# Tokens-on-partitions q, k and v, block-wise loading of x and a compact scan state in a two-layer attention and state-space kernel

## The edit

x of the first sample is loaded ahead of the weights, and that of every further sample block by block: once a block of the result is stored, its place takes the same block of the next sample, whose statistics are made in the scan (the last two blocks at its end). x gets a fifth sample of zeros, so the last sample does the same. LayerNorm's centring and GroupNorm's scale are one 96x96 matrix, made for each sample; the normalized copy of x is gone, and attention's ReLU reads x with scale and bias. The LayerNorm and BatchNorm weights are folded into one 96x128 matrix, and q, k and v come out of one matmul with tokens on partitions, so the variance is one value per partition. q and k are biased and split in three bf16 parts in that form, turned by matmuls with the identity, and the first block's maxima follow three steps behind in the same pipeline of 8 steps plus 3. The scan state, block-diagonal 128x128 per pair of heads before, is 128x64, and its product with C is two 64x64 matmuls where it was one 128x128. The fixed lists of the scan are in another order, and one of three meetings is gone.

```diff
-        state = shaped(take(NT * P), NT, P)
-        st_dec = shaped(take(HP * P), HP, P)
+        state = shaped(take(NT * HD), NT, HD)
+        st_dec = shaped(take(HP * HD), HP, HD)
...
+            src = x.rearrange("b (t p) l -> (b t) p l", p=P)
+            for t in range(CT):
+                sp.dma_start(xs_[:, t, :], src[t]).then_inc(s[f"x_loaded{t}"], 16)
...
-                sp.wait_ge(s["stored"], ONE + b * (16 * CT * NB))
-                own(sp)
-                for t in range(CT):
-                    src = x.rearrange("b (t p) l -> (b t) p l", p=P)
-                    sp.dma_start(xs_[:, t, :], src[b * CT + t]).then_inc(s[f"x_loaded{t}"], 16)
-                for dst, src in ((w_qkv, wqkv), (w_proj, wproj)):
-                    sp.dma_start(dst, src[:]).then_inc(s["attw_loaded"], 16)
+                sp.dma_start(w_proj, wproj[:]).then_inc(s["attw_loaded"], 16)
...
+                def reload(G, i, half):
+
+                    sp.wait_ge(s["stored"], ONE + 16 * CT * (G + 1))
+                    own(sp)
+                    for m in range(CT):
+                        sp.dma_start(xs_[:, m, bass.ds(i * TB, TB)],
+                                     src[(b + 1) * CT + m, :, bass.ds(i * TB, TB)]).then_inc(s[f"x_block{half}"], 16)
...
-                with sp.Fori(1, NB - 1) as i:
+                for i in range(1, NB - 1):
                     G = sp.snap(b * NB + i)
                     repeat_c(sp.snap(G + 1))
-                    store(sp.snap(G - 1), sp.snap(i - 1))
+                    store(sp.snap(G - 1), i - 1)
+                    reload(sp.snap(G - 1), i - 1, (i - 1) % 2)
                 for i in (NB - 2, NB - 1):
-                    store(b * NB + i, i)
+                    store(sp.snap(b * NB + i), i)
+                    reload(sp.snap(b * NB + i), i, i % 2)
...
+        def centre_pe(pe, b, u):
+
+            pe.wait_ge(s["xsq_ready"], ONE + NB * b + u)
+            nc.tensor.matmul(ps[0:PD, 0, :], cen_w[:], xs_[0:PD, 0, u * TB:(u + 1) * TB], start=True, stop=True)\
+                .then_inc(s["cen_mm"], 1)
+
+        def xvar_pe(pe, b, u):
+
+            pe.wait_ge(s["xsq_ready"], ONE + NB * b + u + 1)
+            pe.wait_ge(s["std_ready"], ONE + NB * b + u)
+            for c in range(NC):
+                mm = nc.tensor.matmul(ps[:, 6, c:c + 1], sq[0:PD, u % 2, c * P:(c + 1) * P], mean96, start=True,
+                                      stop=True)
+            mm.then_inc(s["xvar_mm"], 1)
+
+        def qkv_pe(pe, b, u):
+
+            pe.wait_ge(s["tok_ready"], ONE + NB * b + max(u - 1, 0))
+            for c in range(NC):
+                mm = nc.tensor.matmul(ps[:, 2 + u % 2, c * P:(c + 1) * P], xc[0:PD, u % 2, c * P:(c + 1) * P], w_all[:],
+                                      start=True, stop=True)
+            mm.then_inc(s["qkv_mm"], 1)
+
+        def turn_qk_pe(pe, b, u):
+
+            pe.wait_ge(s["split_done"], ONE + NB * b + u + 1)
+            pe.wait_ge(s["qk_stacked"], ONE + NB * b + u)
+            for w in range(2):
+                for c in range(NC):
+                    mm = nc.tensor.matmul(ps[0:QR, 4 + w, c * P:(c + 1) * P], qk_p[:, u % 2, c, w * QR:(w + 1) * QR],
+                                          kb[:, B_ID:B_ID + P], start=True, stop=True)
+            mm.then_inc(s["qk_turned"], 1)
+
+        MAX0 = (1, 7)
...
+        def first_max_pe(pe, b, u, half):
+
+            pe.wait_ge(s["qk_stacked"], ONE + NB * b + u + 1)
+            for mt in (2 * half, 2 * half + 1):
+                n = NC * u + mt
+                pe.wait_ge(s["max_read"], ONE + NB * NC * NB * b + max(n - 1, 0))
+                nc.tensor.matmul(ps[:, MAX0[n % 2], :], q_st[0:QR, mt * P:(mt + 1) * P],
+                                 k_st[0:QR, u * TB:(u + 1) * TB], start=True, stop=True).then_inc(s["max_scores"], 1)
...
-        PE_AT = ("a0 s e0 x m1 e1 e2 Z0",
-                 "a1 e0 y d x w e1 e2 Z1",
-                 "a6 s e0 y e1 a2 x e2 w a3 Z2 Z3",
...
+        PE_AT = ("s e0 a0 x e1 m1 e2 a1 Z0",
+                 "e0 x y d e1 w e2 Z1 a6",
+                 "s x e0 y e1 a2 e2 a3 w Z2 Z3",
...
-                nc.tensor.matmul(y[t], state[:, HP * hf + t, :], c_dec[:, d, t, :], start=(t == 0), stop=False,
-                                 skip_group_check=True)
+                for par in range(2):
+                    rr = slice(64 * par, 64 * par + 64)
+                    nc.tensor.matmul(y[t][rr, :], state[rr, HP * hf + t, :], c_dec[rr, d, t, :], start=(t == 0),
+                                     stop=False, skip_group_check=True)
...
+                pe.wait_ge(s["ab_ready"], ONE + 2 * b + 1)
+                nc.tensor.matmul(ps[0:PD, 6, 0:1], cen, gn_ab[0:PD, 0, 1:2], start=True, stop=True)\
+                    .then_inc(s["cen_bias"], 1)
+                pe.wait_ge(s["cen_ready"], ONE + b + 1)
+                pe.wait_ge(s["cen_b_ready"], ONE + b + 1)
+                centre_pe(pe, b, 0)
+                for k in range(NB + 3):
+                    if k < NB:
+                        xvar_pe(pe, b, k)
+                        qkv_pe(pe, b, k)
+                    if k + 1 < NB:
+                        centre_pe(pe, b, k + 1)
+                    if k >= 3:
+                        first_max_pe(pe, b, k - 3, 0)
+                    if 0 <= k - 2 < NB:
+                        turn_qk_pe(pe, b, k - 2)
+                    if k >= 3:
+                        first_max_pe(pe, b, k - 3, 1)
                 turn_pe(pe, b * NB, b * NB)
...
+        def xc_act(act, b, u):
+
+            act.wait_ge(s["cen_mm"], ONE + NB * b + u + 1)
+            act.wait_ge(s["qkv_mm"], ONE + NB * b + max(u - 1, 0))
+            nc.scalar.activation(xc[0:PD, u % 2, :], ps[0:PD, 0, :], ACT.Identity, bias=cen_b[:])\
+                .then_inc(s["xc_ready"], 1)
+            act.wait_ge(s["xvar_mm"], ONE + NB * b + max(u - 1, 0))
+            nc.scalar.activation(sq[0:PD, u % 2, :], ps[0:PD, 0, :], ACT.Square, bias=cen_b[:])\
+                .then_inc(s["xsq_ready"], 1)
+
+        def std_act(act, b, u):
+
+            act.wait_ge(s["xvar_mm"], ONE + NB * b + u + 1)
+            nc.scalar.activation(std[:, u, :], ps[:, 6, 0:NC], ACT.Sqrt, bias=eps()).then_inc(s["std_ready"], 1)
+
+        def high_act(act, b, u):
+
+            d = u % 2
+            act.wait_ge(s["qk_biased"], ONE + NB * b + u + 1)
+            act.wait_ge(s["qk_turned"], ONE + NB * b + max(u - 1, 0))
+            q, k = (qk_p[:, d, :, w * QR:(w + 1) * QR].rearrange("p c (g e) -> p c g e", g=QG) for w in range(2))
+            f = [qk_f[:, d, :, w * QK:(w + 1) * QK].unsqueeze(2).broadcast_to([P, NC, 3, QK]) for w in range(2)]
+            nc.scalar.copy(q[:, :, 0:3, :], f[0])
+            nc.scalar.copy(k[:, :, 1:6:2, :], f[1]).then_inc(s["high_ready"], 1)
+
+        def stack_act(act, b, u):
+
...
+                            for m in range(CT):
+                                r = slice(PD, P) if m == 0 else slice(0, P)
+                                nc.scalar.activation(cat[r, m, :], xs_[r, m, blk], ACT.Relu, bias=gn_ab[r, m, 1:2],
+                                                     scale=gn_ab[r, m, 0:1]).then_inc(s["skip_relu"], 1)
...
+        def bias_pool(pool, b, u):
+
+            d = u % 2
+            pool.wait_ge(s["tok_ready"], ONE + NB * b + u + 1)
+            pool.wait_ge(s["high_ready"], ONE + NB * b + max(u - 1, 0))
+            nc.gpsimd.tensor_tensor(qk_f[:, d, :, :], tok[:, d, :, PD:P],
+                                    b_row[:, PD:P].unsqueeze(1).broadcast_to([P, NC, 2 * QK]), ALU.add)\
+                .then_inc(s["qk_biased"], 1)
+            nc.gpsimd.tensor_tensor(v_t[:, u * NC:(u + 1) * NC, 0:PD], tok[:, d, :, 0:PD],
+                                    b_row[:, 0:PD].unsqueeze(1).broadcast_to([P, NC, PD]), ALU.add)\
...
+            pool.wait_ge(s["high_ready"], ONE + NB * b + u + 1)
+            step(nc.gpsimd.tensor_tensor(r, f, both(1), ALU.subtract))
+            step.join()
+            own(pool)
+            rest = [r[:, :, w, :].unsqueeze(2).broadcast_to([P, NC, 2, QK]) for w in range(2)]
+            step(nc.gpsimd.tensor_copy(q[:, :, 3:5, :], rest[0]))
+            step(nc.gpsimd.tensor_copy(k[:, :, 2:5:2, :], rest[1]))
+            step.join()
+            nc.gpsimd.tensor_tensor(at(0, 5), r[:, :, 0, :], at(0, 4), ALU.subtract)
+            nc.gpsimd.tensor_tensor(at(1, 0), r[:, :, 1, :], at(1, 4), ALU.subtract).then_inc(s["split_done"], 1)
...
+        def tok_dve(dve, b, u):
+
+            dve.wait_ge(s["std_ready"], ONE + NB * b + u + 1)
+            V.reciprocal(rstd[:, u, :], std[:, u, :]).then_inc(s["rstd_ready"], 1)
+            dve.wait_ge(s["rstd_ready"], ONE + NB * b + u + 1)
+            dve.wait_ge(s["qkv_mm"], ONE + NB * b + u + 1)
+            dve.wait_ge(s["v_biased"], ONE + NB * b + max(u - 1, 0))
+            V.tensor_tensor(tok[:, u % 2, :, :], shaped(ps[:, 2 + u % 2, :], NC, P),
```

(188 more changed lines are left out.)

226 lines of the change are left out of this document (47 added, 179 removed), and 35 rows, old and new, of tables (ACT_AT, DVE_AT, PE_AT).

## What the kernel has to compute

```python
x = x + attention(group_norm(x)); x = x + ssd(group_norm(x))
# attention
xn = layer_norm(x[:, :96]) * ln_w + ln_b
q, k, v = split(bn1(w_qkv @ xn), 16, 16, 96)
out = v @ softmax(q^T k / 4)^T
y = bn2(w_proj @ relu(concat(out, x[:, 96:])))
# ssd
z, xBC, dt = split(in_proj @ x); xBC = silu(conv3x3(xBC)); dt = softplus(dt + bias)
h_t = exp(dt_t A) h_(t-1) + dt_t B_t x_t;  y_t = C_t h_t + D x_t      # 12 heads of 64, state 64
out = out_proj @ (((layer_norm(y) * norm_w + norm_b) * z)
```

## The kernel as it stood

| what | value |
|---|---|
| time, median of 3 runs | 5820.68 us (5820.56 to 5820.87) |
| profiled execution: own time, span | 5821.12 us, 5819.3 us |
| busy share of the span | PE 86%, DVE 65%, ACT 47%, POOL 31% |
| granted PE clock, mean | 0.906 of full |
| chain that ended last | PE 67%, DVE 16%, issue 9%, ACT 5%, POOL 2%, DMA 1% |
| L1447, DVE, one maximum over 128x512 | 0.687 us, x1024 |
| L1764, DVE, statistics of one 128x512 block of x, first sample | 14.34 us for 24 |

### Profiler output for the unedited kernel

How to read it: one execution, slowest core, us unless ns; L and a number is a source line. 1 busy time by engine, 2 the same in 40 slices (tenths; PEclk the granted TensorE clock), 3 DMA queues, 4 the chain that set the end, 5 groups by cost and what they waited for, 6 DMA issues and landing times.

```text
span 5819.3 us, 72802 instructions
## 1 busy us (share of the span) xinstructions
PE 4984.2 (86%) x18904; PEld 2364.3 (41%) x18904; DVE 3798.5 (65%) x6321; ACT 2726.8 (47%) x4698; POOL 1786.8 (31%) x1976
## 2 busy tenths in 40 slices
PE   4899789998499978999849997899984999789998
PEld 1343444444133344444413334444441333444444
DVE  5554578784655467878465546887846554678784
ACT  3344455553334445555333444555533344455553
POOL 0000255454000025555300003554530000355553
PEclk8899789999689979999968997999996999799999
DMA  2000000000100000000010000000001000000000
GB/s 80 1 0 0 3 10 7 14 8 13 72 1 0 0 2 10 7 14 8 15 70 1 0 0 2 10 7 14 8 17 68 1 0 0 3 10 7 14 8 19
DMA packets 23206, 76.21 MB, mean 13 GB/s; under 512 B 3280, under 2 KB 3792, under 8 KB 20816
## 3 DMA queue, kind: packets, MB, share of 16 engines
q1 hardware_dynamic: 22992, 73.75, 3.6%
HBM read 40.19 MB, written 25.17 MB: 11 GB/s over the span
## 4 chain that ended last, share of the span: by engine, by line
PE 67%; DVE 16%; issue 9%; ACT 5%; POOL 2%; DMA 1%; DVEq 0%; ACTq 0%; SPq 0%; POOLq 0%
PE ps L448 15%; PE ps L611 9%; PE ps L598 7%; PE ps L533 6%; PE ps L421 4%; PE ps L395 4%; PE ps L432 4%; PE ps L695 2%; DVE ps L1516 2%; DVE arena L1438 2%; PE ps L690 2%; PE ps L541 2%; PE ps L369 1%; PE ps L708 1%; DVE arena L1649 1%
## 5 line engine op out<-in xcount | busy, mean ns | idle before, releaser
L448 PE MATMUL ps<-arena 128*97 128x512 f32 x2048 | 1058.7, 600 | 31.3 <-ACT arena L1120 31.3
L1120 ACT ACTIVATE arena<-ps 128x512 f32<-128x512 f32 x1024 | 606.8, 596 | 834.2 <-PE ps L432 831.9
L1516 DVE SCALAR_TENSOR_TENSOR ps<-arena,vec,ps 128x512 f32<-128x512 f32 x1344 | 922.0, 749 | 70.1 <-ACT ps L1023 60.7
L1447 DVE TENSOR_REDUCE maxes<-ps 128x1 f32<-128x512 f32 x1024 | 674.5, 687 | 436.7 <-PE ps L395 429.2
L1346 POOL TENSOR_TENSOR x_sample<-x_sample,arena 128x512 f32 x96 | 121.6, 1267 | 2092.8 <-ACT arena L1111 2092.8
L845 ACT ACTIVATE arena<-ps 128x384 f32<-128x384 f32 x768 | 371.4, 484 | 659.8 <-PE ps L664 490.6
L533 PE MATMUL ps<-x_sample,w_in 128*128 (+2 forms) x1344 | 646.0, 620 | 1.8 <-ACT arena L1009 1.8
L598 PE MATMUL ps<-x_sample,w_in 128*128 (+1 forms) x1152 | 555.4, 624 | 17.7 <-DVEq L1653 15.9
L611 PE MATMUL ps<-arena,w_out 128*128 128x512 f32 x1152 | 525.6, 607 | 22.3 <-DVE arena L1865 22.3
L1274 POOL TENSOR_TENSOR arena<-arena 128x384 f32<-128x384 f32 x256 | 292.9, 1144 | 787.0 <-ACT arena L845 787.0
L448 PEld LDWEIGHTS ps<-arena 128*97 128x97 f32 x2048 | 326.8, 165 | 351.0 <-ACT arena L1120 146.3
(11 more groups left out here) (192 smaller groups left out, 7735.7 us busy)
## 6 DMA issues: line engine op xcount, KB each, us to landing
x_sample<-x SPq DMA_DIRECT2D x12, 2048.0 KB, 13.5
out<-x_sample SPq DMA_DIRECT2D x96, 256.0 KB, 2.0
w_in<-win SPq DMA_DIRECT2D x4, 2496.0 KB, 23.9
arena<-arena SPq DMA_DIRECT2D x64, 128.0 KB, 2.3
arena<-wproj SPq DMA_DIRECT2D x4, 576.0 KB, 18.5
w_out<-wout SPq DMA_DIRECT2D x1, 1152.0 KB, 7.7
kf<-consts SPq DMA_DIRECT2D x1, 618.5 KB, 3.7
arena<-wqkv SPq DMA_DIRECT2D x4, 108.0 KB, 17.1
```

The costliest lines, as they stand in the source:

```text
L448: mm = nc.tensor.matmul(ps[0:97, bass.ds(out_bank(qb), 1), :].rearrange("p a n -> p (a n)"), v_t[:, st - 1, :], p_sb[:, (st - 1) % 4, :], ...
L1120: nc.scalar.activation(p_sb[:, st % 4, :], ps[:, st % 2, :], ACT.Exp, scale=QK ** -0.5).then_inc(s["exps"], 1)
L1447: V.tensor_reduce(maxes[:, n // NB, n % NB:n % NB + 1], ps[:, 2 + n % 2, :], AX.X, ALU.max)\
L1516: ins = V.scalar_tensor_tensor(shaped(acc[:, t, :], ROWS, W) if last else bank, pre[:, t, dy:dy + ROWS, dx:dx + W], vec[:, V_CW + 9 * t + ...
```

## A guess before measuring

Latency was taken to bound the stretch between samples and up to the first scores, the matrix engine the scan. Sum: 5821 - 54 - 8 + 7 - 164 - 24 = 5578 us, 8 times in 10 within 5480 to 5690.

## Timing with the edit

Faster: a run takes 7.7% less time than it did.

The changed kernel takes 5369.94 us (5367.53 to 5375.66, 4 runs) where the kernel before takes 5820.77 us: a ratio of 0.9226, 95% interval 0.9215 to 0.9238, 451 us less. 5578 us were forecast, with a range from 5480 to 5690. The direction was right, the saving nearly twice the forecast.

A forecast was written before the change was run, and what follows sets the result against it.

The forecast's parts named there:

- The pipeline: GroupNorm to first block's maxima: 126.9 us become 11 steps, 8 us per full step, 86 us; saves 41 us per sample, 164 us.
- The scan: Matrix engine stays the limit; shorter state operations on vector engine and POOL, less added statistics, may save 6 us per sample, 24 us.
- The state product: In the scan: split into two 64x64 halves, half-width products costing half as much, so no added time expected.
- The load: Between samples: x's load goes off the path, 2.2 us of transfer stays; 18 us saved at each of three boundaries, 54 us.
- The first sample: Start of the kernel: gains some 8 us, since its statistics overlap the loading.
- The last sample's needless reload: End of the kernel: the last sample pays about 7 us for a reload of zeros.
- The other side: Halves do not overlap, state product doubles (four times 50 us), pipeline 13 us per step: about 5870 us; slower given 0.04.

## Afterwards

### Why the forecast fell short

**The main cause.** 451 us went by the medians. With both traces cut at the GroupNorms and at each sample's last residual add, 242 us lie between the two GroupNorms, where q, k, v and the first block's maxima became one pipeline, 165 us in the scan and 42 us at the three borders between samples. The prediction had 164, 24 and 54 us for these. The largest part that it missed is in the scan: the new order of the fixed lists, worth 137 us in the runs, stood in its sum at nothing.

**The pipeline: the mechanism was right, its size was not.** The prediction said that the serial chain (with eight reciprocals of 3.36 us) would give way to a pipeline of 11 steps, 8 us for a full one, 86 us in all, with the PE's work priced at the low clock. It took 61.3 us. The 8 us were right for that clock: the one full step of sample 2 that ran at half the clock took 8.02 us (8.05 in sample 4), with the PE busy throughout. What failed is that this price stood for nearly all of the steps. The first steps, still without maxima, took 6.84 us. Behind the full one the granted clock rose to its full value, a 512-column product fell from 1.72 to 0.86 us, and three full steps took 14.0 us, 10 us less than at 8. The last full step and the three behind it, which hold only maxima and turns, took 14.1 us together, where the forecast had about 31 (four elevenths of 86). The granted clock was 0.50 in the first steps and 1.00 in the three full ones. These two levels are what the Trainium skill says in "TensorE: Matmul & The Clock Gate", section "What's actually happening": 1.2 and 2.4 GHz, chosen by how busy the engine has been. The trace agrees (0.50 granted, then products of half the length).

That the maxima belong between the steps is shown by taking the 32 maxima out of the steps and putting them behind the last one: the clock then stays at half, all steps take 6.84 us, the maxima stand alone for 24 us, and the kernel takes 5461.8 us, 92 us more. So the overlap with the maxima, with the clock that comes with it, is 92 of the 242 us; how much of the 92 is the clock alone was not tested. The other 150 are left for the new form itself, which no run took apart. Of the chain before, the eight long reciprocals were 27 us per sample, 107 us in all, and they are no longer on it; that is read from the chains.

**The scan: here the forecast was wrong in kind.** The prediction took the PE as the limit of the scan and allowed 6 us per sample for shorter operations on the vector engine and POOL. The step that failed is this term: the new order of the lists was part of the change, and the sum had nothing for it. The scan's saving was 41 us per sample. With the old lists put back in the changed kernel the time is 5507.1 us, so 137 us hang on the order alone. With the old state put back it is 5444.4 us, 74 us more; the compact state alone in the kernel before saves 40 us. By the traces the lists give 25 to 32 us per sample and the state 10 to 16, each more when the other is there.

A PE that is busy 92% of the time (443.8 of 480.9 us in five scan blocks before) still left 37 us of waits there, and its busy time was not fixed either: at a granted clock of 0.96 it was 443.8 us, at 0.99 it is 436.4. In these blocks the granted clock stood at half for 34 us before, for 31 us in the changed kernel with the old lists, and for 10 us now. Idle time now is 21.7 us. That the higher clock follows from the shorter gaps is read from these numbers and was not tested by itself.

**Which place in the lists does it is not settled.** No single wait shrinks by the whole amount, and the orders cannot be credited to one engine: with the old order for PE and the vector engine alone the kernel takes 5572.6 us, for ScalarE and POOL alone 5525.8, neither better than with all four old (5507.1). What is shown is that the four lists have to fit each other.

**The state product: right.** The prediction said that two 64x64 halves would cost no more than one 128x128 product. Five scan blocks have 35.5 us for 480 records of halves, where 240 records of whole products took 35.8 us. With the wide state put back in the changed kernel the PE is as busy as without it (435.6 and 436.4 us), and the vector engine has 16.6 us more work. The Trainium skill has the halves' independence in "TensorEngine Tiling (Array Packing)", section "Key Properties": tiles of the array work in parallel. The trace agrees.

**The load: right, a little smaller.** 18 us were forecast at each border, 14.0 came. The last block's transfer is 3.13 us instead of the 2.2 forecast, and behind the last statistics some 4 us are left in which the engines meet and turn the loop; no wait for data shows there. The first sample gained 3.1 us of the 8: x comes first now, but the weights land at 31.9 us instead of 17.7, and the constants made from them keep the vector engine until 38.7 us. The last sample's needless reload cost 6.8 us, as forecast (7).

**The other side was added up wrongly.** The prediction's worst case was a state product that doubles (200 us) and a pipeline of 13 us per step, at about 5870 us. Its own terms give more: 200 us and 5 us more in each of 8 to 11 steps of four samples (160 to 220 us) on top of 5578 are 5940 to 6000 us. Neither came: the product did not double, and no full step took more than 8.05 us.

### What to carry to other kernels

Price a stage at both clock levels if the change fills the PE's gaps there: with independent work between the steps of a latency chain one step grew from 6.84 to 8.02 us at half the clock, and those behind it took 4.7 us at the full clock, a third less than without that work. Where engines in a stage run fixed lists of pieces, read a new order as a change in its own right, on all engines together: here it was worth 137 us, and either half of it alone was no better than none. A high busy share does not bound what a change can save: nearly the same work kept the PE busy for 445.6 us beside 33.5 us of gaps and for 436.4 us beside 21.7 us.

### What the runs showed that was not expected

- With only half of the lists new the kernel is no faster than with none new (5507.1 us): 5572.6 us with those of ScalarE and POOL new is clearly slower, 5525.8 us with those of PE and the vector engine new is within 0.3%, with intervals that overlap.
- The statistics of the next x, about 10 us of vector work in five blocks, show little in the scan: 846.2 us per sample with them (the changed kernel with the old lists), 844.9 without them (the kernel before with the compact state). The two also differ in the vector engine's loop, which is written out in the first.
- The attention behind the pipeline became about 4 us longer per sample (from the maxima to the second GroupNorm 436.9 before, 441.1 after, sample 2). The ReLU that reads x with scale and bias (L1156) stands on its chain now; this was not tried by itself.
